# Merged experts and scan: two sums in DRAM, rows turned one expert ahead, a second bank for gate values

### What is the reference?

```python
x = x + _L1_ffn_ref(_layernorm(x), ...)             # experts
x = x + _L2_xattn_ref(ctx_1024, _layernorm(x), ...) # scan; the second argument is z

# _L1_ffn_ref
scores = softmax(xf @ w_cls.T)
_, topk_idx = top_k(scores + bias, 8)          # of 32 experts and 32 null experts
...
gu = einsum('ech,ehf->ecf', buf, w_gate_up)    # buf: up to 128 token rows per expert
g, u = split(gu, 2, axis=-1)
act = silu(g) * u
y = einsum('eci,eih->ech', act, w_down)
routed_out = einsum('tk,tkh->th', w_r, y_exp)  # weighed sum over a token's experts
out = routed_out * (1.0 + w_z.sum(-1, keepdims=True))

# _L2_xattn_ref, after projections and a convolution
def step(state, inp):                          # 256 time steps, 16 states
    d, b, c, u = inp
    dA = exp(d[..., None] * A)
    state = state * dA + (d * u)[..., None] * b[:, None, :]
    y = einsum('bdn,bn->bd', state, c)
    return (state, y)
y = y + D[None, :, None] * x
y = y * silu(z)
```

### Which lines change?

The sum in DRAM becomes two: even experts add to one (which starts as x), odd experts to the other (which starts as zeros). A scatter waits for the expert two before. At the end both sums are read back and added on VectorE. Rows are gathered two slots ahead in place of one, and `turn` and `copy_turned` for expert e + 1 stand in slot e, with two buffers for the turned rows. From expert 28 (`ALONE`) on, even experts put gate values and y into the bank that held the scan's decays, and `hide(e)` stands ahead of `lower(e - 1)`.

```diff
@@ -1076,6 +1077,7 @@
         state = s.sb("state", [P, 2, 2, HALF])
         prod = s.sb("prod", [P, 2, 2, HALF])
         t_exp, sz, yz = conv, t_one, relu
+        odd_sums = conv[:, :, :].rearrange("p e (x d) -> p (e x) d", d=DM)
         du = c.XN[:, :, :].rearrange("p (e x) d -> p e (x d)", e=2)
         y_first = c.XNT[:, :, 0:HALF]
 
@@ -1102,10 +1104,10 @@
         found = s.sb("found", [P, E1])
         row = s.sb("row", [P, E1], mybir.dt.uint32)
         xg = s.sb("xg", [P, 4, DM + E1])
-        y = s.sb("y", [P, 2, DM])
+        y = s.sb("y", [P, 4, DM])
         gu = s.sb("gu", [P, 4, KD, 2 * P])
         down = s.sb("down", [P, 4, DM])
-        xgT = s.sb("xgT", [P, KD * P])
+        xgT = s.sb("xgT", [P, 2, KD * P])
         tanh = s.sb("tanh", [P, P])
         both = s.sb("both", [P, P])
         act = s.sb("act", [P, P])
@@ -1116,7 +1118,7 @@
         rstd = s.sb("rstd", [P, NT])
         shift = s.sb("shift", [P, NT])
         xn_rows = nc.dram_tensor("xn_rows", (P + N, DM + E1), F32, kind="Internal").ap()
-        sum_rows = nc.dram_tensor("sum_rows", (P + N, DM), F32, kind="Internal").ap()
+        sum_rows = [nc.dram_tensor(f"sum_rows{k}", (P + N, DM), F32, kind="Internal").ap() for k in range(2)]
 
         v_chain, a_chain = s.sem("v_chain"), s.sem("a_chain")
         in_psum, last_tap, taps_ready = s.sem("in_psum"), s.sem("last_tap"), s.sem("taps_ready")
@@ -1138,9 +1140,10 @@
         list_in_psum, list_copied, list_spread, row_ready = s.sem("list_in_psum"), s.sem("list_copied"), s.sem("list_spread"), s.sem("row_ready")
         gathered, turned, xgT_ready = [s.sem(f"gathered{k}") for k in range(4)], s.sem("turned"), s.sem("xgT_ready")
         hidden, tanh_done, both_ready, act_ready = s.sem("hidden"), s.sem("tanh_done"), s.sem("both_ready"), s.sem("act_ready")
-        lowered, y_ready, scattered = s.sem("lowered"), s.sem("y_ready"), s.sem("scattered")
+        lowered, y_ready, scattered = s.sem("lowered"), s.sem("y_ready"), [s.sem(f"scattered{k}") for k in range(2)]
 
         x_back = [s.sem(f"x_back{h}") for h in range(NH)]
+        odd_back, x_summed = [s.sem(f"odd_back{h}") for h in range(NH)], s.sem("x_summed")
         half_set, var_ready, rstd_ready, shift_ready = s.sem("half_set"), s.sem("var_ready"), s.sem("rstd_ready"), s.sem("shift_ready")
         sz_ready, yz_ready, yt_in_psum = s.sem("sz_ready"), s.sem("yz_ready"), s.sem("yt_in_psum")
         block = s.block()
@@ -1159,6 +1162,9 @@
         two = lambda ap: ap.rearrange("p (b l) -> p b l", b=2)
         columns = lambda h: slice(h * HALF, (h + 1) * HALF)
         is_expert = lambda e: 0 <= e <= LAST
+        ALONE = STEPS - AFTER + 1
+        hid = lambda e: DECAY if e >= ALONE and e % 2 == 0 else HID
+        of_sum = lambda e: 16 * (e // 2)
 
         def wait_inputs(eng, n):
             wait(eng, dbu_ready_v, vector_inputs(n))
@@ -1166,7 +1172,7 @@
 
         @block.sync
         def _(sp):
-            sp.dma_start(sum_rows[P:P + N].rearrange("(t p) d -> p t d", p=P), c.X[:, :, :]).then_inc(sums_out, 16)
+            sp.dma_start(sum_rows[0][P:P + N].rearrange("(t p) d -> p t d", p=P), c.X[:, :, :]).then_inc(sums_out, 16)
 
             def load(e):
                 wait(sp, hidden, e - 3)
@@ -1175,23 +1181,29 @@
                 sp.dma_start(down[:, e % 4, :], c.d["down1"][e]).then_inc(down_in[e % 4], 16)
 
             sp.wait_ge(blank_set, 1)
-            sp.dma_start(sum_rows[0:P], blank[:, 0:DM]).then_inc(sums_out, 16)
+            for k in range(2):
+                sp.dma_start(sum_rows[k][0:P], blank[:, 0:DM]).then_inc(sums_out, 16)
             sp.dma_start(xn_rows[0:P], blank[:, :]).then_inc(rows_out, 16)
             xn_table = xn_rows[P:P + N].rearrange("(t p) d -> p t d", p=P)
             sp.wait_ge(ln.xn_ready, NT)
             sp.dma_start(xn_table[:, :, 0:DM], c.XN[:, :, :]).then_inc(xn_out, 16)
             for e in range(3):
                 load(e)
+            sp.dma_start(sum_rows[1][P:P + N].rearrange("(t p) d -> p t d", p=P),
+                         blank[:, 0:DM].unsqueeze(1).to_broadcast([P, NT, DM])).then_inc(sums_out, 16)
             sp.wait_ge(comb_ready, 1)
             sp.dma_start(xn_table[:, :, DM:DM + E1], comb[:, :, :]).then_inc(rows_out, 16)
             for e in range(3, E1):
                 load(e)
-            sp.wait_ge(scattered, 16 * E1)
-            sums = sum_rows[P:P + N].rearrange("(t p) d -> p t d", p=P)
+            for k in range(2):
+                sp.wait_ge(scattered[k], of_sum(E1))
+            sums = [sum_rows[k][P:P + N].rearrange("(t p) d -> p t d", p=P) for k in range(2)]
             for h in range(NH):
-                sp.dma_start(c.X[:, 4 * h:4 * h + 4, :], sums[:, 4 * h:4 * h + 4, :]).then_inc(x_back[h], 16)
+                sp.dma_start(c.X[:, 4 * h:4 * h + 4, :], sums[0][:, 4 * h:4 * h + 4, :]).then_inc(x_back[h], 16)
+                sp.dma_start(odd_sums[:, 4 * h:4 * h + 4, :], sums[1][:, 4 * h:4 * h + 4, :]).then_inc(odd_back[h], 16)
             for h in range(NH):
                 sp.wait_ge(x_back[h], 16)
+                sp.wait_ge(odd_back[h], 16)
 
         @block.tensor
         def _(pe):
@@ -1258,6 +1270,7 @@
             def turn(e):
                 pe.wait_ge(gathered[e % 4], 16 * (e // 4 + 1))
                 wait(pe, xgT_ready, e)
+                pe.wait_ge(list_copied, 2)
                 for kt in range(KD):
                     ins = nc.tensor.transpose(c.bank[:, TURN, kt * P:(kt + 1) * P], xg[:, e % 4, kt * P:(kt + 1) * P], c.ident[:, :])
                 ins.then_inc(turned, 1)
@@ -1266,17 +1279,19 @@
                 pe.wait_ge(gu_in[e % 4], 16 * (e // 4 + 1))
                 pe.wait_ge(row_ready, 2)
                 pe.wait_ge(xgT_ready, e + 1)
-                wait(pe, y_ready, e)
+                wait(pe, y_ready, e - 1 if e > ALONE else e)
+                if e >= ALONE:
+                    pe.wait_ge(scanned, STEPS)
                 for half in range(2):
                     for kt in range(KD):
-                        ins = MM(c.bank[:, HID, half * P:(half + 1) * P], gu[:, e % 4, kt, half * P:(half + 1) * P],
-                                 xgT[:, kt * P:(kt + 1) * P], start=(kt == 0), stop=(kt == KD - 1))
+                        ins = MM(c.bank[:, hid(e), half * P:(half + 1) * P], gu[:, e % 4, kt, half * P:(half + 1) * P],
+                                 xgT[:, e % 2, kt * P:(kt + 1) * P], start=(kt == 0), stop=(kt == KD - 1))
                 ins.then_inc(hidden, 1)
 
             def lower(e):
                 pe.wait_ge(down_in[e % 4], 16 * (e // 4 + 1))
                 pe.wait_ge(act_ready, e + 1)
-                MM(c.bank[:, HID, DM:2 * DM], act[:, :], down[:, e % 4, :], start=True, stop=True).then_inc(lowered, 1)
+                MM(c.bank[:, hid(e), DM:2 * DM], act[:, :], down[:, e % 4, :], start=True, stop=True).then_inc(lowered, 1)
 
             for h in range(NH):
                 project_in(h)
@@ -1312,11 +1327,14 @@
 
             for n in range(1, SLOTS):
                 e = n - AFTER
-                if is_expert(e - 1):
+                if is_expert(e - 1) and e <= ALONE:
                     lower(e - 1)
                 if is_expert(e):
-                    turn(e)
                     hide(e)
+                if is_expert(e - 1) and e > ALONE:
+                    lower(e - 1)
+                if is_expert(e + 1):
+                    turn(e + 1)
                 if n + 2 < STEPS:
                     if n + 2 == STATES:
                         pe.wait_ge(bc_ready, 2)
@@ -1415,18 +1433,18 @@
 
             def copy_turned(e):
                 a.wait_ge(turned, e + 1)
-                wait(a, hidden, e)
-                nc.scalar.copy(xgT[:, :], c.bank[:, TURN, 0:DM]).then_inc(xgT_ready, 1)
+                wait(a, hidden, e - 1)
+                nc.scalar.copy(xgT[:, e % 2, :], c.bank[:, TURN, 0:DM]).then_inc(xgT_ready, 1)
 
             def tanh_of_half(e):
                 a.wait_ge(hidden, e + 1)
                 wait(a, act_ready, e)
-                nc.scalar.activation(tanh[:, :], c.bank[:, HID, 0:P], ACT.Tanh, scale=0.5).then_inc(tanh_done, 1)
+                nc.scalar.activation(tanh[:, :], c.bank[:, hid(e), 0:P], ACT.Tanh, scale=0.5).then_inc(tanh_done, 1)
 
             def weigh_y(e):
                 a.wait_ge(lowered, e + 1)
-                wait(a, scattered, 16 * (e - 1))
-                nc.scalar.activation(y[:, e % 2, :], c.bank[:, HID, DM:2 * DM], ACT.Identity,
+                wait(a, scattered[e % 2], of_sum(e - 2))
+                nc.scalar.activation(y[:, e % 4, :], c.bank[:, hid(e), DM:2 * DM], ACT.Identity,
                                      scale=xg[:, e % 4, DM + e:DM + e + 1]).then_inc(y_ready, 1)
 
             chain.done(nc.scalar.activation(a_neg[:, :, :], c.a_log2[:, :, :], ACT.Exp))
@@ -1462,14 +1480,16 @@
 
             for n in range(1, SLOTS):
                 e = n - AFTER
-                if is_expert(e - 1):
```

(28 more changed lines are left out.)

### Where does the old version spend its time?

How to read it: one execution, slowest core, us unless ns; L and a number is a source line. 1 busy time by engine, 2 the same in 40 slices (tenths; PEclk the granted TensorE clock), 3 DMA queues, 4 the chain that set the end, 5 groups by cost and what they waited for, 6 DMA issues and landing times. The chain is left out here.

```text
span 1174.1 us, 16462 instructions
## 1 busy us (share of the span) xinstructions
PE 892.4 (76%) x4956; PEld 650.9 (55%) x4956; DVE 867.6 (74%) x1504; ACT 609.9 (52%) x1217; POOL 536.2 (46%) x416
## 2 busy tenths in 40 slices
PE   6556756999896999999999966577777734775744
PEld 2122225887784898988989851344444423464523
DVE  5898987788866678788788768887787336465665
ACT  5535525323334777777777735435544222453435
POOL 0676632454544564554645212257778610453022
PEclk8788996999998899999999966789999857887858
DMA  4000006011101100000000030034555420000001
GB/s 108 1 1 0 1 15 239 27 45 36 36 18 45 28 17 26 27 13 27 15 26 13 2 121 1 24 84 114 116 125 125 102 49 10 1 1 2 3 1 36
DMA packets 39538, 49.24 MB, mean 42 GB/s; under 512 B 7664, under 2 KB 32128, under 8 KB 38752
## 3 DMA queue, kind: packets, MB, share of 16 engines
q1 hardware_dynamic: 33344, 39.71, 11.3%
q0 software_dynamic: 6144, 8.92, 4.5%
HBM read 40.87 MB, written 7.75 MB: 41 GB/s over the span
## 5 line engine op out<-in xcount | busy, mean ns | idle before, releaser
L590 POOL TENSOR_TENSOR ssm_dbu<-ssm_du,ssm_b_sb 128x1024 f32<-128x1024 f32 x31 | 73.9, 2384 | 59.8 <-ACT ssm_b_sb L533 36.0
L2078 POOL TENSOR_TENSOR attn_k<-attn_kg,attn_rk 128x512 fp32r<-128x512 f32 x32 | 41.3, 1289 | 127.9 <-ACT attn_rk L1988 111.9
L1605 DVE TENSOR_TENSOR_SCAN mix_state<-bank,mix_dbu 128x1024 f32<-128x1024 f32 x32 | 73.2, 2288 | 25.0 <-POOL mix_dbu L1508 21.8
L280 PE MATMUL bank<-moe_xt,moe_w1s 128*128 128x512 f32 x288 | 76.3, 416 | 7.8 <-ACT moe_act L867 7.8
L655 DVE TENSOR_TENSOR_SCAN ssm_state<-bank,ssm_dbu 128x1024 f32<-128x1024 f32 x32 | 73.0, 2282 | 8.1 <-ACT bank L523 5.5
L894 ACT CAST moe_hid<-moe_scaled 128x512 fp32r<-128x512 f32 x48 | 28.4, 620 | 97.2 <-DVE moe_scaled L1010 97.2
L1508 POOL TENSOR_TENSOR mix_dbu<-XN,mix_b_sb 128x1024 f32<-128x1024 f32 x24 | 68.2, 2844 | 18.1 <-ACT mix_b_sb L1414 13.3
L2008 ACT ACTIVATE attn_probs<-bank,attn_shift,attn_rq 128x256 f32<-128x256 f32 x128 | 71.5, 566 | 5.1 <-DVE attn_shift L2127 4.2
L1520 POOL DMA_INDIRECT sum_rows<-mix_y,mix_row x32 | 51.1, 1598 | 49.4 <-ACT mix_y L1429 35.2
L280 PEld LDWEIGHTS bank<-moe_w2s,moe_hid 128*128 128x128 f32 x576 | 72.2, 191 | 1.9
L280 PE MATMUL bank<-moe_w2s,moe_hid 128*128 128x256 f32 x576 | 72.8, 283 | 0.0
(11 more groups left out here) (397 smaller groups left out, 2507.7 us busy)
## 6 DMA issues: line engine op xcount, KB each, us to landing
mix_gu<-in_gu SPq DMA_DIRECT2D x32, 256.0 KB, 3.3
moe_w<-in_w SPq DMA_DIRECT2D x24, 256.0 KB, 2.6
attn_wqkv<-in_wqkv SPq DMA_DIRECT2D x16, 256.0 KB, 2.7
mix_down<-in_down SPq DMA_DIRECT2D x32, 128.0 KB, 2.1
moe_wraw<-in_up SPq DMA_DIRECT2D x2, 1024.0 KB, 12.5
moe_wraw<-in_down SPq DMA_DIRECT2D x2, 1024.0 KB, 14.4
attn_wo<-in_wo SPq DMA_DIRECT2D x16, 128.0 KB, 2.5
X<-in_x SPq DMA_DIRECT2D x2, 512.0 KB, 5.9
```

The lines of the kernel that those rows point to most:

```text
L280: ins = nc.tensor.matmul(out, x(i), y(j), start=not into and first and n == 0, stop=into or (last and n == len(terms) - 1), skip_group_che ...
L590: nc.gpsimd.tensor_tensor(dbu[:, r, :, :], du[:, :, columns(h)], b_sb[:, r, :].unsqueeze(1).to_broadcast([P, 2, HALF]), ALU.mult).then_inc ...
L1605: nc.vector.tensor_tensor_scan(flat(state[:, n % 2, :, :]), flat(c.bank[:, DECAY:DECAY + 2, :]), flat(dbu[:, n % 2, :, :]), 0.0, ALU.mult, ...
```

### How fast was the old version?

| | before |
|---|---|
| median of 3 runs (lowest to highest) | 1174.62 us (1174.28 to 1176.98) |
| the profiled execution: time, span | 1176.06 us, 1174.1 us |
| mean granted TensorE clock | 0.876 of full speed |
| first and last scan instruction start (L1605, 32 of 2.29 us) | 728.3 us, 916.1 us |
| VectorE idle before scans, released by GpSimd's `mix_dbu` | 21.8 us in 17 cases |
| first and last `weigh_y` start (L1429, 32 of 0.47 us) | 770.7 us, 947.4 us |
| scatters (L1520), starts | 771.4 us to 948.2 us |

### Faster or slower?

New time over old: 0.9967, so close to no change.

The changed kernel took 1172.84 us (median of 20 runs, 1168.87 to 1178.51), the kernel before 1177.25 us in 20 runs beside it (1174.28 to 1183.38). The ratio is 0.9967, with a 95% interval from 0.9953 to 0.998: about 3.9 us less by the ratio (the medians lie 4.4 us apart). The profiled executions have spans of 1174.1 and 1168.8 us, 5.3 us apart.

What follows compares the result with a forecast made beforehand. The prediction took GpSimd to bound the scan slots and the experts to run one behind the other after them. A tail cost of 5.3 less 3.5 us gained, about +2 us on 1174.6, gave 1176.5 us, range 1171.5 to 1181.

Steps and rivals of the forecast that it cites:

- The scan slots stay as they are, since GpSimd sets their pace.: Scan slots: GpSimd sets the pace, so turning rows a slot ahead shortens a chain with slack; no change in length expected.
- An expert after the scan goes from 5.50 to about 4.6 us, which brings 4 us.: Experts after the scan: TensorE's 1.17 us wait for tanh and gate nearly goes, removing about 4 us over four experts.
- the way to 1171 us: Faster case: loads overlap better and the experts alone run at the higher clock, for about 1171 us; chance of faster 0.17.
- About as much of the gain reaches the end, less 0.5 us for two late scatters.: End of the experts: the last two scatters come closely together, so perhaps 3.5 us of about 4 us reach the end.
- The tail pays 5.3 us back.: Tail: four loads end near 10.2 us, then an addition of about 1.25 us; second half's statistics about 5.3 us later.
- The forecast's slower case: Tail: late scatters queue and loads take 4.2 us each, keeping 2 us and costing 8, for 1181 us; chance of slower 0.33.

### Why was the prediction wrong?

The prediction was no change, 1176.5 us from 1174.6: 3.5 us won on the last experts, 5.3 us lost in the tail. The kernel got 0.33% faster (interval 0.2 to 0.47%), 1172.84 us beside 1177.25. That 1172.84 lies between the forecast's bounds, 1171.5 and 1181, is luck: the kernel before took 2.6 us more in these runs than in the three from which the forecast started, and the change of -3.9 us lies below the -3.1 us of the lower bound.

The main cause of the gain is that the experts after the last scan step come every 2.54 us in place of 5.50: the last weigh_y comes 10.4 us earlier after the last scan, and the tail of the two sums gives back 4.5 of that. Of the 10.0 us won between the hide of expert 28 and the last weigh_y, about 5 come from TensorE's clock, which no longer falls, and about 5 from the overlap of one expert with the next.

- *The scan slots stay as they are, since GpSimd sets their pace.* This held: first to last scan took 187.80 us before and 187.49 after, and VectorE's idle time before scans that GpSimd's product released was 21.8 us before and 21.3 after.
- *An expert after the scan goes from 5.50 to about 4.6 us, which brings 4 us.* This step failed: an expert took 2.54 us, and the last weigh_y came 10.4 us earlier. It was right that TensorE's wait of 1.17 us for tanh and gate would go (for all but the last expert). But it took the other durations, hide 2.05 and lower 1.19 us, from rows at a granted clock of 0.50 and carried them over. In the changed kernel the clock stayed at 1.00, and the same instructions took 1.13 and 0.60 us, the turn 0.38 in place of 0.63. The shorter products (1.76 us) and the wait (1.17 us) make 2.93 of the 2.96 us by which an expert got shorter. The forecast's sum was loose besides: hide, lower and 1.1 us for the rest make 4.34 us, not 4.6. That the clock answers to how TensorE is used was shown by filling its gaps in the kernel before with products of no use: the clock stayed at 1.00, an expert took 4.00 us, and the stretch from the hide of expert 28 to the last weigh_y went from 20.0 to 15.0 us. The changed kernel has 10.06 us there, so the clock and the overlap at the upper clock are worth about 5 us each. The Trainium skill, page "TensorE: Matmul & The Clock Gate", part 1 on the clock gate, says that the throttled state is the default and that activity releases it. The traces agree, with 0.50 before and 1.00 with the gaps filled. The prediction named the upper clock only as the way to 1171 us, with no row for what would decide it, and gave a faster kernel a chance of 0.17.
- *About as much of the gain reaches the end, less 0.5 us for two late scatters.* This held: the issue of the loads came 9.9 us earlier after the last scan, of 10.4. It holds because there are two sums. With the change in all but the second sum, the experts were as fast (10.19 us), but the scatters came 4.4 to 4.6 us apart, each when the one before had landed, and the loads were issued 12.97 us after the last weigh_y in place of 5.03; that kernel was no faster than the one before (ratio 1.0011, interval 0.9991 to 1.0031). The Trainium skill, page "DMA: Bandwidth & Descriptors", rules for kernel authors, says why the wait is needed: an accumulating DMA reads its destination and writes it later, and another write that lands in between is lost. No run here shows a lost write; they show the price of the wait.
- *The tail pays 5.3 us back.* The size came near, 4.49 us from the loads' issue to the second half's statistics (10.64 us in place of 6.15), but partly by another path, so that is luck in part. The forecast let the fourth load end 10.2 us after the issue and the second half wait for it. In the trace all was there after 9.37 us or sooner, and VectorE went from the first half to the second without a wait. The first half came later, 6.18 us after the issue in place of 4.22, which is 2.0 us; the two additions of 1.23 us each, one behind the other on VectorE, are the other 2.5. The forecast's slower case, with loads of 4.2 us each for a cost of 8 us, didn't come about; two loads more at 4.2 us make 8.4 even before the addition. The two sums put alone into the kernel before made it 0.47% slower (interval 0.27 to 0.67%).

So the parts need each other. The sums alone lose. Hide ahead with one sum shows no gain at the end. Turned rows and two sums without hide ahead brought an expert to 3.63 us and the kernel to 1175.07 us beside 1176.97 (ratio 0.9989, interval 0.9971 to 1.0007); the second bank and hide ahead took the expert from 3.63 to 2.54 us, and with that the changed kernel's timed runs are clear of the kernel before (0.9953 to 0.998).

### What carries over to other kernels?

Before durations of TensorE are carried from a trace into a forecast, look at the granted clock of their stretch: here a serial chain with waits of at most 1.2 us ran at half the clock, and taking out the waits paid twice, in the waits and in the products. Where a chain is made faster, work out the next limit beneath it first; here a scatter that waits for the landing of the one before took the whole gain in the timed runs. A cost in the tail that loses by itself can be what lets another part win, so price the parts together.

### What did the runs show of the hardware that was not expected?

The clock also fell for a moment within scan slots. The traces of the kernel before and of the changed one have the same such falls, the last at 817 to 820 us. Each of the four experiments has one to three more, at slots of its own: for example at 865 to 868 us with TensorE's gaps filled, at 840 to 846 and 867 to 870 with one sum, at 839 to 842 with the two sums alone. First to last scan took 188.9 to 193.0 us in these four, beside 187.8 and 187.5. In the kernel with turned rows and two sums but without hide ahead, timeline of one such slot (L1253 adds a state's part to y, four rows of products at a time):

```profile
883.50 1.88 PE L1253 MATMUL bank<-mix_prod,ident 128*128 128x512 f32 x4
...
889.53 3.44 PE L1253 MATMUL bank<-mix_prod,ident 128*128 128x512 f32 x4
...
893.43 0.47 ACT L1447 ACTIVATE mix_y<-bank,mix_xg 128x256 f32<-128x256 f32 x1 [3.17 <-PE bank L1294]
...
894.18 1.60 POOL L1540 DMA_INDIRECT sum_rows<-mix_y,mix_row  x1 [1.98 <-ACT mix_y L1447]
```

The windows show the granted clock at 1.00 from 884 to 888 us, 0.57 from 889 to 893, and 1.00 again from 895. The four products took 3.44 us in place of 1.88, lower and weigh_y came behind them, GpSimd held its next product behind the scatter, and the slot took 7.1 us in place of 5.5. This slot cost 1.6 us, in a span whose executions of one kernel lie up to 11 us apart (1172.06 to 1183.53 us over 31 runs of the kernel before); how much of that spread is of this kind isn't known, nor why the clock fell at these slots.
